# Counting keys and exponentials by half steps of four heads in a transformer's attention

**Trace summary.** How to read it: one execution, slowest core, us unless ns; L and a number is a source line. 1 busy time by engine, 2 the same in 40 slices (tenths; PEclk the granted TensorE clock), 3 DMA queues, 4 the chain that set the end, 5 groups by cost and what they waited for, 6 DMA issues and landing times. The chain is left out here.

```text
span 6247.6 us, 105809 instructions
## 1 busy us (share of the span) xinstructions
PE 5055.6 (81%) x30082; PEld 2815.3 (45%) x30082; DVE 4759.0 (76%) x9898; ACT 3672.9 (59%) x6753; POOL 1968.8 (32%) x1119
## 2 busy tenths in 40 slices
PE   8978998889888889988998966777777777777776
PEld 2235555555555555555555532333333333333332
DVE  2037777767777677777777747999999999999997
ACT  4546666656666666665666644555555555555554
POOL 0001000000010011000001115666666666666665
PEclk9989999999999999999999987888888888888888
DMA  9953433333333333332333312322333333333322
GB/s 108 110 64 49 52 47 47 47 50 48 47 49 46 51 47 51 49 47 46 49 47 47 51 21 89 104 100 100 100 101 101 104 105 105 104 101 103 102 100 85
DMA packets 354962, 448.78 MB, mean 72 GB/s; under 512 B 45079, under 2 KB 288704, under 8 KB 354848
## 3 DMA queue, kind: packets, MB, share of 16 engines
q1 hardware_dynamic: 354848, 447.41, 37.2%
HBM read 282.94 MB, written 9.38 MB: 47 GB/s over the span
## 5 line engine op out<-in xcount | busy, mean ns | idle before, releaser
L731 ACT ACTIVATE arena<-ps 128x394 f32<-128x394 f32 (+1 forms) x2048 | 904.8, 494 | 858.7 <-PE ps L646 857.3
L1149 POOL TENSOR_TENSOR arena<-arena 128x916 f32<-128x916 f32 x512 | 1125.2, 2201 | 730.3 <-DVE arena L1483 554.7
L1387 ACT ACTIVATE ps<-arena 128x456 f32<-128x456 f32 x1024 | 650.2, 641 | 1051.0 <-DVE arena L1483 1049.4
L836 DVE TENSOR_REDUCE arena<-ps 128x2 f32<-128x394 f32 (+1 forms) x2048 | 1056.7, 556 | 113.0 <-PE ps L625 113.0
L1483 DVE TENSOR_TENSOR_SCAN arena<-ps,arena 128x458 f32<-128x458 f32 x1024 | 1077.6, 1092 | 50.4 <-DVE arena L1491 39.2
L521 POOL TENSOR_SCALAR arena<-arena 128x788 bf16<-128x788 f32 x128 | 108.4, 847 | 2907.7 <-DVE arena L811 2907.7
L644 PE MATMUL ps<-arena 96*128 96x197 bf16 (+1 forms) x4096 | 807.0, 252 | 6.6 <-issue 5.4
L646 PE MATMUL ps<-arena 128*128 128x197 bf16 (+1 forms) x4096 | 803.2, 251 | 0.0
L625 PE MATMUL ps<-arena 96*128 96x197 bf16 (+1 forms) x4096 | 560.2, 255 | 146.2 <-DVE arena L836 122.6
L1261 PE MATMUL ps<-arena 128*128 128x458 bf16 x1024 | 297.2, 373 | 407.3 <-DVE arena L1491 407.3
L1491 DVE TENSOR_TENSOR arena<-arena,ps 128x916 f32<-128x916 f32 x512 | 555.7, 1085 | 54.2 <-PE ps L1261 53.0
(11 more groups left out here) (195 smaller groups left out, 8584.3 us busy)
## 6 DMA issues: line engine op xcount, KB each, us to landing
arena<-brows SPq DMA_DIRECT2D x512, 458.0 KB, 3.7
arena<-arena SPq DMA_DIRECT2D x1536, 98.5 KB, 4.1
arena<-in_x SPq DMA_DIRECT2D x192, 196.0 KB, 19.1
out<-arena SPq DMA_DIRECT2D x32, 128.0 KB
out<-arena SPq DMA_DIRECT2D x32, 101.0 KB
brows<-arena SPq DMA_DIRECT2D x32, 57.2 KB, 1.8
arena<-in_txt SPq DMA_DIRECT2D x32, 32.0 KB, 3.4
arena<-in_L_tok_qkv_w SPq DMA_DIRECT2D x4, 192.0 KB
```

The costliest lines, as they stand in the source:

```text
L731: sc.activation(probs[0:KT[t], ap, t, 2 * j:2 * j + 2].rearrange("p b n -> p (b n)"), ps[0:KT[t], 2 + j, 0:2 * NT], ACT.Exp).then_inc(sems ...
L836: dve.tensor_reduce(negmax[0:KT[t], ap, t, 2 * j:2 * j + 2], ps[0:KT[t], j, 0:2 * NT].rearrange("p (b n) -> p b n", b=2), AX.X, ALU.max, n ...
L1149: pool.tensor_tensor(flat(inp[:, n % 2]), flat(du[:, par]), flat(brep[:, n % RING]), ALU.mult).then_inc(sems["m_inp"], 1)
L1387: sc.activation(images(ps[:, k, 0:S2])[:, :, 1:S], images(delta[:, par, k])[:, :, 1:S], ACT.Exp, scale=amat[:, n:n + 1]).then_inc(sems["m_ ...
```

**Timings so far.**

| | before |
|---|---|
| device time, median of 3 | 6247.22 us (6246.55 to 6249.17) |
| the profiled execution, its own time | 6249.37 us |
| its span in the profile | 6247.6 us |
| TensorE matmul (PE), share of the span | 81% |
| VectorE (DVE) | 76% |
| ScalarE (ACT) | 59% |
| 700 to 3300 us (inside the layers): PE busy | 2320.06 of 2600 us |
| the same: DVE busy | 1922.79 us |
| the same: ACT busy | 1701.64 us |
| the same: granted clock | 0.97 |

**Task.**

```python
for i in range(DEPTH):                                    # 4 layers
    y = layernorm(h, ln1_w[i], ln1_b[i])
    qkv = (y @ qkv_w[i] + qkv_b[i]).reshape(B, NTOK, 3, HEADS, hd)
    q, k, v = qkv.transpose(2, 0, 3, 1, 4)
    attn = softmax(einsum('bhnd,bhmd->bhnm', q, k) * scale, axis=-1)
    o = einsum('bhnm,bhmd->bhnd', attn, v)
    h = h + (o.transpose(0, 2, 1, 3).reshape(B, NTOK, DIM) @ proj_w[i] + proj_b[i])
    y = gelu(layernorm(h, ln2_w[i], ln2_b[i]) @ fc1_w[i] + fc1_b[i])
    h = h + (y @ fc2_w[i] + fc2_b[i])
```

**Modification.** Before, a half step had two exponentials, one for each bank of two heads, and `a_keys` and `a_exp` counted banks (16 for a unit). Now one exponential instruction takes both banks, `a_keys` and `a_exp` count half steps (8 for a unit), TensorE signals once after the four heads, and it waits for the exponential of the half step before ahead of its first head, where before it waited for each bank by itself. Scores and maxima go on by banks.

```diff
--- before.py
+++ after.py
@@ -314,7 +314,7 @@
         for n_ in "a_scores a_max a_hi a_res a_mid a_lo a_mT a_mrows a_keys a_exp a_pv a_sums a_logsum a_rsum a_out".split():
             sem(n_)
         STEPS = 4
-        PER = {"a_scores": 16, "a_max": 16, "a_keys": 16, "a_exp": 16}
+        PER = {"a_scores": 16, "a_max": 16, "a_keys": 8, "a_exp": 8}
         W = {n_: PER.get(n_, STEPS) if n_[:2] == "a_" else 1 for n_ in sems if n_[:2] in ("p_", "t_", "a_")}
 
         def credit(eng, names):
@@ -482,7 +482,7 @@
                             done(sp, name, u)
                             passed(sp)
                             if g == 0 and part == 0:
-                                done(sp, "a_keys", shift(u, -2), 15)
+                                done(sp, "a_keys", shift(u, -2), 7)
                                 passed(sp)
                             for t, (qt, kt) in enumerate(zip(Q_TERMS, K_TERMS)):
                                 if max(qt, kt) == part:
@@ -637,17 +637,15 @@
                     elif name == "keys":
                         if t == 0:
                             done(pe, "a_mrows", u, i)
+                        done(pe, "a_exp", u, 2 * i + t - 1)
                         for hh in range(HG):
-                            if hh % 2 == 0:
-                                done(pe, "a_exp", u, 2 * (2 * i + t - 1) + hh // 2)
                             o = ps[0:KT[t], 2 + hh // 2, (hh % 2) * NT:(hh % 2 + 1) * NT]
                             pe.matmul(o, ks[:, HG * g + hh, b * NT + t * P:b * NT + t * P + KT[t]],
                                       qs[:, HG * g + hh, b * NT:(b + 1) * NT], start=True, stop=False)
                             last = pe.matmul(o, msel[:, hh, 0:KT[t]], mrows[:, ap, 0:NT], start=False, stop=True)
-                            if hh % 2 == 1:
-                                last.then_inc(sems["a_keys"], 1)
+                        last.then_inc(sems["a_keys"], 1)
                     elif name == "values":
-                        done(pe, "a_exp", u, 2 * (2 * i + 1) + 1)
+                        done(pe, "a_exp", u, 2 * i + 1)
                         done(pe, "a_out", u, i - 1)
                         for t_ in range(2):
                             for hh in range(HG):
@@ -726,10 +724,9 @@
                     ap = i % 2
                     if name == "keys":
                         done(sc, "a_pv", u, i - 2)
-                        for j in range(2):
-                            done(sc, "a_keys", u, 2 * (2 * i + t) + j)
-                            sc.activation(probs[0:KT[t], ap, t, 2 * j:2 * j + 2].rearrange("p b n -> p (b n)"),
-                                          ps[0:KT[t], 2 + j, 0:2 * NT], ACT.Exp).then_inc(sems["a_exp"], 1)
+                        done(sc, "a_keys", u, 2 * i + t)
+                        sc.activation(probs[0:KT[t], ap, t].rearrange("p (a b) n -> p a (b n)", a=2),
+                                      ps[0:KT[t], 2:4, 0:2 * NT], ACT.Exp).then_inc(sems["a_exp"], 1)
                     elif name == "norm":
                         done(sc, "a_sums", u, i)
                         done(sc, "a_out", u, i - 2)
@@ -847,7 +844,7 @@
                         dve.tensor_tensor(mp[:, :, 2 * HG:3 * HG], negres[:, ap], mp[:, :, HG:2 * HG], ALU.subtract).then_inc(sems["a_lo"], 1)
                     elif name == "mrow":
                         done(dve, "a_mT", u, i)
-                        done(dve, "a_keys", u, 2 * (2 * (i - 2) + 1) + 1)
+                        done(dve, "a_keys", u, 2 * (i - 2) + 1)
                         dve.tensor_copy(mrows[0:32, ap, 0:NT], ps[0:32, 7, 0:NT]).then_inc(sems["a_mrows"], 1)
                     elif name == "values":
                         done(dve, "a_pv", u, i)
```

**Outcome.** Run time went up by 1.4%.

The changed kernel takes 6336.11 us (median of 4 executions, 6324.73 to 6340.29) where the kernel before takes 6246.89 us beside it (median of 4): a ratio of 1.0140, 95% interval 1.0122 to 1.0157, or 89 us more. The prediction was 6283 us with 6230 to 6335 us as its range, so the direction came as forecast and the size did not.

What follows compares the result with a forecast made beforehand. The prediction took TensorE, the fullest engine, as held up by short chains through ScalarE and VectorE. It summed 0.25 + 0.25 - 0.2 = 0.3 us a unit, times 128 is 38 us: 6283 us, 6230 to 6335 us 8 times in 10.

Steps and rivals of the forecast that it cites:

- the variance matmul of the second layer norm (L598): Behind the exponential at 1505.17 us: ends 0.25 us later, paid in full because TensorE already stands still 0.42 us once a unit.
- the keys behind half step (2, 0): Behind the exponential at 1508.84 us: it ends 0.25 us later, and TensorE's next keys need all of it.
- the size of the merged instruction: ScalarE's exponential over 788 columns: about 0.77 us where the pair took 0.88 us, 0.1 us less where keys are already there.
- the sum: For one unit of the layers: 0.25 + 0.25 - 0.2 = 0.3 us, times 128 units is 38 us.
- each late end: Merged exponentials at 1505.17 and 1508.84 us, where ScalarE waits for keys: each ends 0.25 us later.
- the saving in (2, 1) and (3, 0): Exponentials on the way to the residual addition (L578), where TensorE waits 0.86 us: together 0.2 us back.
- the other half steps: Remaining half steps: over a microsecond of other TensorE work lies between them and should hide their share.
- The strongest way to the other side: TensorE's slack absorbs the late ends, leaving only ScalarE's 0.2 us saving at L578: about 6222 us; chance of faster 0.15.

Runs made afterwards that it cites:

- run 128: Not a follow-up run: words of the sentence "The layers run 128 units", which says how many units the layers have; no kernel or measured time belongs to it.

**Why the prediction was right about the direction and wrong about the size.**

**The main cause.** The layers run 128 units, each with four attention steps i of two half steps t, named (i, t) below. The kernel is slower because the exponential of a half step now starts only when all four heads' keys are done, 0.35 us later than the first of the two did, and ends 0.29 to 0.30 us later, in two places of each unit where TensorE waits for what hangs on it. A kernel with this late start and two exponentials as before took 6362.21 us (ratio 1.0199), even more than the changed one, so it is not the merged instruction itself; a kernel with two exponentials and the early start, in which only TensorE's release was counted by half steps, took 6244.58 us (ratio 1.0008). At full clock a unit went from 24.57 to 25.10 us; times the 127 distances between 128 units that is 67 us of the 89. (L598 is the variance matmul of the second layer norm and runs once in a unit; a unit is measured from one to the next.)

**Right: where it would be paid.** The prediction said that the late end would be paid in full at the variance matmul of the second layer norm (L598) and at the keys behind half step (2, 0). TensorE's wait at the first went from 0.42 to 0.72 us a time; with the merge in half step (1, 1) alone it went to 0.78 and nothing else moved. At the second the keys start 0.18 us later and the feed-forward product behind the layer norm another 0.11, together 0.29. The prediction let the keys need the whole of it; in sum it comes to the same. Its price was 0.25 us for each; measured 0.30 and 0.29.

**Wrong: the size of the merged instruction, and with it the sum.** The prediction put 788 columns at 0.77 us, from two rows of different kinds (an exponential of 394 columns from PSUM, a logarithm of 197 from SBUF) and the slope between them, 0.67 ns a column. The merged instruction takes 0.823 us; from 394 to 788 columns the slope is (823 - 494) / 394 = 0.835 ns. So a merge saves 0.06 us and not 0.1 (0.88 to 0.89 us for a pair, 0.82 merged). This one term enters all others: each late end is 0.04 to 0.05 us later than reckoned, and the saving in (2, 1) and (3, 0) is 2 x 0.06 = 0.12 us instead of 0.2. With the merge only in the two half steps where the keys had long been there, a unit went from 24.57 to 24.45 us. The sum was 0.3 us a unit; with the measured terms it is 0.30 + 0.29 - 0.12 = 0.47. That is the largest part of the miss, 0.17 us a unit or 22 us. (The sum's 38 us give 6285 us and not the 6283 us that was stated.)

The Trainium skill, page "ScalarE: Activation LUTs", section "What ACT_TABLE_LOAD costs", gives 186 ns + 0.833 ns for each column with immediate scale and bias, and says that instructions back to back overlap by about 93 ns. The traces agree in the slope (0.835) and the overlap (2 x 0.494 less the pair's 0.89 is 0.10 us). For 394 and 788 columns the figures of the Trainium skill give, as an estimate, 514 and 842 ns. The squares of 394 columns, which read SBUF, took 515 ns (L707 before), but the exponentials, which read PSUM, 494 and 823 ns. Estimated from the figures of the Trainium skill a merge would save 186 - 93 ns, 0.09 us; the measured 0.06 decides.

**Missed: a small step at the keys of (1, 0).** The prediction let the other half steps hide their share. They do: with the merge in just those four a unit stayed at 24.58 us. But the new counting itself adds 0.07 us, ahead of keys that wait for the maxima and not for an exponential; it is there with two exponentials for each half step and only TensorE's release counted by half steps (24.65 us). Its cause is open. With it the terms come to 0.54 us, where the units measured 0.53.

**Missed: the clock.** The prediction turned 0.3 us a unit into time at one and the same clock. In the profiled executions the layers had 198 us at half clock instead of 171, which cost 112 instead of 101 us; the layers grew 79 us where the waits explain 67. The median of the changed kernel lies another 11 us above its profiled execution (6324.73 us at a granted clock of 0.926; the others 6335.97 to 6340.29 us at 0.919 to 0.924), while the kernel before has its median 2 us below its own (6249.37 us). The sum is 67 + 11 - 3 + 11 + 2 us, with 3 us less ahead of the first unit, and gives the 89 but for rounding. That the lower clock follows from the change was not shown: two kernels whose units were longer by 0.36 us, with one exponential in a unit merged, got more full clock than before (0.99 against 0.97 in the layers).

**The strongest way to the other side** was that TensorE's slack takes up the late ends and only ScalarE's saving is left, 6222 us. At L598 nothing was absorbed: TensorE was already standing, and its wait grew by the full 0.30 us. Behind (2, 0) the keys took up 0.11 us, as the exponentials had ended 0.16 us ahead of them and now end 0.05 us ahead, and came 0.18 us later; but the layer norm's work on ScalarE stands behind the same exponential, and through it the feed-forward product came the full 0.29 us later. And where only the saving was left, with the merge in (2, 1) and (3, 0), a unit was 0.12 us shorter and the layers 14 us shorter in the profile, but the kernel took 6247.28 us, ratio 1.0012 (1.0001 to 1.0024), as the time outside the layers was 12 us longer in it.

**What to carry to other kernels.**

Joining two instructions that each waited for their own input saves 0.06 us here and gives up the 0.35 us by which the first could start ahead, so the result came 0.29 us later. It pays only where both inputs are there before the engine is; look at the idle bracket ahead of each, per place in the loop and not as a mean over the line. Price a wider instruction from rows of the same function and the same memory, and measure a change of a few tenths of a us in a loop by the loop's period at full clock beside the kernel's time, which the granted clock can move by as much.

**What the runs showed of the hardware that was not expected.**

- ScalarE's exponential over 788 columns in two PSUM banks took 823 ns, over 394 in one bank 494 ns, and two of the latter back to back 0.88 to 0.89 us: one instruction over both banks is the shorter, by 0.06 us.
- A merged exponential released by the second of two signals from the keys began 0.06 us later than one released by the single signal for four heads (2.07 and 2.01 us into the unit, with the keys' last matmul ending at 1.97 us in both). Why is open.
- Two kernels with units 0.36 us longer than 24.57 us ran the layers with 61 to 87 us at half clock instead of 171 in their profiled executions, while the changed kernel, with units 0.53 us longer, had 198 us. In the two former this gave back 42 and 54 us, about as much as their longer units cost.
